# Order of VectorE's work within a unit: the low half of h before or after the other work

**Profile.** How to read it: one execution, slowest core, us unless ns; L and a number is a source line. 1 busy time by engine, 2 the same in 40 slices (tenths; PEclk the granted TensorE clock), 3 DMA queues, 4 the chain that set the end, 5 groups by cost and what they waited for, 6 DMA issues and landing times.

```text
span 2104.7 us, 29593 instructions
## 1 busy us (share of the span) xinstructions
PE 2075.6 (99%) x9716; PEld 951.7 (45%) x9716; DVE 1800.3 (86%) x3023; ACT 1416.3 (67%) x2466; POOL 459.1 (22%) x370
## 2 busy tenths in 40 slices
PE   8999999999999999999999999999999999999999
PEld 4444444444444444444444444444444444444444
DVE  8877988899889989887989888888998899877776
ACT  6777667766776686668666766677667666666665
POOL 6400122212321321122112311231132213200000
PEclk9999999999999999999999999999999999999999
DMA  7000323122222221312212232041222233100000
GB/s 206 6 11 11 91 66 76 44 68 56 71 61 67 71 56 61 82 26 61 73 45 71 56 81 63 25 96 56 67 56 71 61 76 81 31 7 10 11 11 5
DMA packets 106186, 117.84 MB, mean 56 GB/s; under 512 B 53168, under 2 KB 83504, under 8 KB 106032
## 3 DMA queue, kind: packets, MB, share of 16 engines
q1 hardware_dynamic: 106032, 115.95, 21.6%
HBM read 86.31 MB, written 17.30 MB: 49 GB/s over the span
## 4 chain that ended last, share of the span: by engine, by line
PE 86%; DVE 8%; ACT 3%; issue 3%; DMA 0%; POOL 0%; SPq 0%; ACTq 0%; DVEq 0%
PE bank L545 10%; PE bank L558 9%; PE bank L560 9%; PE bank L559 9%; PE bank L534 9%; PE bank L532 9%; PE bank L533 9%; PE bank L546 9%; PE bank L547 9%; DVE bank L834 3%; DVE h_lo L840 2%; ACT silu_sb L647 1%; DVE arena L948 1%; PE bank L617 1%; PE bank L597 1%
## 5 line engine op out<-in xcount | busy, mean ns | idle before, releaser
L647 ACT ACTIVATE silu_sb<-bank,scal 128x512 f32<-128x512 f32 x1024 | 703.2, 687 | 615.9 <-PE bank L534 611.8
L834 DVE SCALAR_TENSOR_TENSOR bank<-silu_sb,scal,bank 128x512 f32<-128x512 f32 x992 | 745.4, 751 | 283.6 <-ACT silu_sb L647 280.3
L840 DVE TENSOR_TENSOR h_lo<-bank,h_hi 128x512 f16<-128x512 f32 x992 | 674.1, 680 | 0.1
L654 ACT ACTIVATE h_hi<-bank 128x512 f16<-128x512 f32 x992 | 585.4, 590 | 6.3 <-DVE bank L834 5.1
L545 PE MATMUL bank<-xn,wu_hi 128*128 128x512 f16 x1024 | 389.0, 380 | 15.3 <-DVE h_lo L840 12.5
L532 PE MATMUL bank<-xn,wg_hi 128*128 128x512 f16 x1024 | 388.1, 379 | 2.5 <-DVE wg_lo L822 2.5
L558 PE MATMUL bank<-h_hi,wd_lo 128*128 128x512 f16 x1024 | 388.1, 379 | 0.7 <-DVE wd_lo L822 0.7
L546 PE MATMUL bank<-xn,wu_hi 128*128 128x512 f16 x1024 | 388.1, 379 | 0.0
L547 PE MATMUL bank<-xn,wu_lo 128*128 128x512 f16 x1024 | 388.1, 379 | 0.0
L534 PE MATMUL bank<-xn,wg_lo 128*128 128x512 f16 x1024 | 388.1, 379 | 0.0
L533 PE MATMUL bank<-xn,wg_hi 128*128 128x512 f16 x1024 | 388.1, 379 | 0.0
(11 more groups left out here) (126 smaller groups left out, 1343.4 us busy)
## 6 DMA issues: line engine op xcount, KB each, us to landing
arena<-rep_scratch SPq DMA_DIRECT2D x128, 512.0 KB, 7.1
rep_scratch<-arena SPq DMA_DIRECT2D x16, 512.0 KB, 2.6
x_tok<-in_L_attn_x SPq DMA_DIRECT2D x16, 256.0 KB, 5.3
term_scratch<-arena SPq DMA_DIRECT2D x8, 512.0 KB, 3.4
arena<-term_scratch SPq DMA_DIRECT2D x8, 512.0 KB, 3.2
arena<-rden_scratch SPq DMA_DIRECT2D x8, 512.0 KB, 8.6
out<-x_tok SPq DMA_DIRECT2D x16, 256.0 KB, 2.4
arena<-in_L_ffn_Wg SPq DMA_DIRECT2D x4, 512.0 KB, 8.8
```

Of the source, the lines that this page charges most:

```text
L647: act.activation(silu_sb[:, n % 3, :], gate_ps[n % NG][:, :], ACT.Silu, scale=unscale[G[group(n)]]).then_inc(sem("silu"), 1)
L654: act.activation(h_hi[:, n % NH, :], up_ps[n % NUP][:, :] if n >= NC else h_sb(n), ACT.Copy).then_inc(sem("h_hi"), 1)
L834: dve.scalar_tensor_tensor(up_ps[n % NUP][:, :] if n >= NC else h_sb(n), silu_sb[:, n % 3, :], (h_scale if n >= NC else h_first)[group(n)] ...
L840: dve.tensor_tensor(h_lo[:, n % NH, :], up_ps[n % NUP][:, :], h_hi[:, n % NH, :], ALU.subtract).then_inc(sem("h_lo"), 1)
```

**Old kernel.**

- time, median of 3 runs: 2106.57 us (2105.96 to 2108.25)
- the profiled execution: time, span: 2106.5 us, 2104.7 us
- TensorE (PE) matmul busy: 2075.6 us, 99% of the span
- VectorE (DVE) busy: 1800.3 us, 86%
- ScalarE (ACT) busy: 1416.3 us, 67%
- GpSimd (POOL) busy: 459.1 us, 22%
- granted TensorE clock: 9 tenths or more in every slice; 1.00 in each stretch asked for
- chain that ended last: PE 86%, DVE 8%, ACT 3%, issue 3%

**Computes.**

```python
def linear_attention(x):                     # q, k, v = x @ Wq.T, x @ Wk.T, x @ Wv.T in 16 heads of 8
    phi_q, phi_k = elu(q) + 1, elu(k) + 1
    for t in tokens:                         # running sums over the tokens of one batch
        S = S + phi_k[t][:, None] * v[t][None, :]
        z = z + phi_k[t]
        out[t] = (phi_q[t] @ S) / (sum(phi_q[t] * z) + 1e-5)
    return out @ Wo.T + bo

def ffn(x):                                  # Wg, Wu: (8, 128, 512); Wd: (8, 512, 128)
    return sum((silu(x @ Wg[e]) * (x @ Wu[e])) @ Wd[e] for e in range(8))

x = x + 0.5 * ffn(layernorm(x))
x = x + linear_attention(layernorm(x))
x = x + 0.5 * ffn(layernorm(x))
```

**Change tried.** In each step n of VectorE's loop, `low(n - 1)` is called directly behind `h(n)`, ahead of the step's other work in `dve_at[n]`, where it was called behind that work. Nothing else is changed: the operations, their operands, their waits and the other engines' programs are the same.

```diff
             for n in range(FIRST, LAST):
                 if 0 <= n < NU:
                     h(n)
+                if NC <= n - 1 < NU:
+                    low(n - 1)
                 for kind, i in dve_at[n]:
                     if kind == "w_max":
                         w, j = i
...
                         dve.scalar_tensor_tensor(watt_lo[i][:, :], watt_t[i][:, :], scale[Q + i], watt_hi[i][:, :],
                                                  ALU.mult, ALU.subtract).then_inc(sem("watt_lo"), 1)
-                if NC <= n - 1 < NU:
-                    low(n - 1)
```

**Outcome.** Run time stayed within half a per cent, down by 0.43%.

The kernel takes 2097.99 us after the change (median of 6 runs, 2096.53 to 2099.38) against 2106.73 us before (6 runs): 8.7 us less, a ratio of 0.9957 with a 95% interval of 0.9945 to 0.9969. The direction was forecast, and the time lies in the range; the gain is less than half of the 21 us that the sum gave.

What follows compares the result with a forecast made beforehand. TensorE was taken to bound the kernel, waiting at the up product for the low half, about 28 us lost. Three quarters recovered, about 21 us: 2106.6 - 21 = 2085.6, said as 2086 us, range 2075 to 2101.

Steps and rivals of the forecast that it cites:

- the 21 us that the sum gave: Whole kernel: three quarters of the estimated 28 us lost at the up product recovered, about 21 us, giving 2086 us.
- TensorE's frequent wait is for the low half of h: First up-product matmul (L545) waits for the low half to free its bank; at most 47.4 us lost, about 28 estimated.
- The early low half gains what stood between h and the low half: VectorE's step: slack rises from 1.0 to 1.6 us in an ordinary unit; behind a scan, gain is a whole scan's length.
- Three quarters of the whole 28 us are recovered: TensorE's up-product waits: about 21 us recovered; some lateness remains after two scans in a row, VectorE being 86% loaded.
- The high half does not hold the low half up: ScalarE makes the high half beside h, so it should not delay VectorE's low half; no size given.
- lateness is passed on through the next h: VectorE, after two scans in a row: some lateness remains and passes through the next h; no separate size given.
- The strongest way to a slower time: ScalarE's 47 shift waits grow up to 32 us; gain cancelled and about 10 us more reaching TensorE gives 2117 us.

**Why the prediction had the direction and missed the size.**

The main cause of the measured outcome: calling the low half earlier in VectorE's step freed the up product's bank in time in nearly every ordinary unit (TensorE's loss there fell from 14.5 to 1.5 us), gained next to nothing in the 15 units around each of the eight exponentials (9.9 us before, 9.7 us after), and pushed the layer norm's shift behind the low half, which cost 4 to 5 us. The kernel became 8.7 us faster, 2106.7 to 2098.0 us.

Point by point:

- *TensorE's frequent wait is for the low half of h, and it costs about 28 us, between the 12.5 us of idle matmuls and the 47.4 us of idle weight loads.* Right. From the starts of the matmuls it was 26.1 us, 24.4 of them where VectorE makes the low half.
- *The early low half gains what stood between h and the low half, 0.7 us in an ordinary unit and a scan's length in others.* Right for units away from the exponentials: the slack of an ordinary one went from 1.0 to 1.6 us, and 13.0 of 14.5 us came back, nine tenths, more than the three quarters that were taken.
- *Three quarters of the whole 28 us are recovered.* This step failed, and it holds most of the error: half was, 13.0 of 26.1 us, which is 8 us less than the 21. The slack was read in one unit of nine matmuls, which take 1.94 us, and carried over to all, less a quarter for scans in a row. Near an exponential the schedule sets the down products aside, and TensorE asks for a new up bank every 1.29 us; VectorE takes 1.25 us for h and the low half alone, and 1.97 us with one operation of the attention beside them. Where VectorE has next to no idle time there (at most 0.1 us over the last five units), in four of the eight batches, the order of its work only moved the wait to later units, and the loss even grew, from 6.1 to 7.0 us; in two batches in which it idles 1.4 to 1.8 us the loss fell from 2.4 to 1.3 us, so that the sum hardly changed, in part by chance. The runs show the split between the two kinds of units: with the early low half only near the exponentials the kernel took 2107.1 us against 2107.5 before, no gain; with it only away from them 2097.1 us, the whole gain; and with the down products no longer set aside the waits ahead of the exponentials were gone, 6.3 us to nothing (the kernel was then slower than before, 2109.2 against 2106.5 us, since 19.0 us were lost in the open gap behind the exponentials).
- *The high half does not hold the low half up; lateness is passed on through the next h.* The first is shown: VectorE's idle time before the low half is 0.1 us in all, before and after. The second was not tried by itself, and no run contradicts it.
- *The strongest way to a slower time: ScalarE waits 47 times for a shift that comes 0.69 us later, up to 32 us, and ScalarE has room for most of that.* The mechanism was real and nearly of the size given: ScalarE's wait grew by 26.9 us, from 39.6 to 66.5. That it has room held for most, but the prediction priced the rest at nothing. With the shift put ahead of the low half, and all else as in the change, ScalarE's wait was 41.8 us and the kernel took 2093.7 us, 13.8 us faster than before in place of 8.7. So 4 to 5 us were given back through the shift: 2.5 us at the first matmuls of the attention's projections, which wait for ScalarE's evacuations, and 1.7 us at the up product itself.

Together, 8 us less recovered at the up product than forecast (1.7 of them through the shift) and some 4.5 us given back at projections and other lines of the attention make up the 12 us between forecast and result.

Why the waits near the exponentials are there is shown too. With VectorE's scans and products of the attention narrowed from 512 to 32 columns there, those ahead of the exponentials fell from 6.3 to 1.1 us and the kernel took 2095.3 us, but those behind grew from 3.4 to 5.7 us. With copies in place of the exponentials, so that no table is loaded, those behind fell to nothing, those ahead stayed at 6.2 us, and the kernel took 2093.6 us. What would be left with both was not tried; nor was the later residual, which at one place moved a projection's wait (0.8 us), tried by itself.

**What to carry to other kernels.**

Moving work earlier within an engine's list pays where the engine has time to spare over a few units and only the order makes a buffer come free too late; price it per stretch, by the pace of the engine that waits there, and count no gain where the moved engine runs without a gap (here 6.1 us lost before and 7.0 us after). Look at what is pushed behind: a tiny operation that another engine waits for (0.15 us here) should stay in front of a long one, since putting it back added about half of what the whole change had given (13.8 against 8.7 us).

**What the runs showed of the hardware.**

An exponential of 128x1024 takes no longer than a copy of that size (1.06 and 1.05 us); what copies in its place saved were the table loads (17 in the profile of the changed kernel, 1 with the copies), one of 1.28 us ahead of the exponentials of a batch and one ahead of the next silu. In the profile of the changed kernel the high half ends at 585.73 us (585.13 + 0.60), the table load runs from 585.75 to 587.03, and the exponential starts at 587.04: a switch costs its load and little else. The Trainium skill ("ScalarE: Activation LUTs", What ACT_TABLE_LOAD costs) gives about 1283 ns for the load, which the trace has, and about 2.66 us for a switch with its drain, which it does not; by the trace a switch is 1.3 us here.

A wait of TensorE can cost more than its length. With the down products no longer held back to fill the gap of the exponentials, a wait of 2.14 us that ended at 597.4 us was followed by a granted clock that fell from 2.4 to 1.2 GHz: it is 0.50 from 598.3 to 601.6 us, and 0.72 over the stretch around that (columns: stretch, its length, busy time and count of PE, PEld, DVE, ACT and POOL, granted clock, DMA share, GB/s):

```profile
580.00:597.00 17.00, 15.28 (x71) 6.75 (x69) 13.95 (x20) 14.91 (x25) 4.99 (x4) 1.00 0.08 15
597.00:603.00 6.00, 5.59 (x19) 2.22 (x20) 3.90 (x7) 2.82 (x6) 0.00 (x0) 0.72 0.02 4
603.00:620.00 17.00, 17.00 (x80) 7.71 (x79) 16.13 (x24) 10.56 (x18) 2.54 (x2) 1.00 0.15 62
```

Such a fall came behind three of that kernel's eight equal waits in the profiled execution, and behind none of the shorter waits near the exponentials in the profile of the changed kernel. By the starts of the matmuls each of the three cost 1.7 us, 5 us of the 12.7 us by which this kernel's profiled span was longer than the changed kernel's. Why three of the eight and not the others stays open.
